# One wait for eight row gathers in place of one for two, in the gather queue of a graph network kernel

## The chip, the cores and the metric

The kernel runs on one core of one Trainium2 chip. The metric is device time in microseconds (us). A core has TensorE (PE; PEld is its weight load), VectorE (DVE), ScalarE (ACT), GpSimd (POOL) and SyncE (SP), which issues most DMAs. POOL issues the indirect DMAs here.

## The reference

Two layers of graph attention (4 heads of 32 features) over 12500 nodes, a residual and a layer norm, then one message passing layer with a segment maximum, a residual and a layer norm. The 212500 edges are sorted by destination. Cut to what matters:

```python
def gat_conv(x, edge_index, W, att_src, att_dst, bias):   # twice
    h = (x @ W).reshape(N, HEADS, HEAD_DIM)
    e = leaky_relu(a_src[src] + a_dst[dst])
    ex = jnp.exp(e - segment_max(e, dst)[dst])
    alpha = ex / (segment_sum(ex, dst)[dst] + 1e-16)
    return segment_sum(h[src] * alpha[:, :, None], dst) + bias
...
msgs = z[edge_dst] @ Wd + z[edge_src] @ Ws + edge_weight[:, None] * ww + bm
agg = segment_max(msgs, edge_dst)
return relu(z @ W1a + agg @ W1b + b1) @ W2 + b2
```

What both kinds of layer need is the row of a node table for each edge's source: a gather from HBM.

## The kernel before, in words

**Batches.** Edges lie in chunks of 128 (one edge in each partition), and 32 chunks make a batch: `CB = 32`, `NB = 52` batches. The kernel makes three passes over all batches, `l = 0, 1` for the attention layers and `l = 2` for the maximum. The tile `G` holds a ring of `RING = 5` batches. For each chunk POOL issues one indirect DMA (L650) that fetches 128 table rows (528 bytes each for l < 2, 512 bytes for l = 2) into `G[:, r, c, :]`, so a batch has 32 gathers and the kernel has 4992. Every engine runs its own program of the same form, `batches(engine, body)`: bodies 0 to 4 written out, 5 to 46 in a hardware loop of five bodies per turn, 47 to 51 written out. In the loop, wait values are computed in registers; in the written-out bodies they are constants.

**Selection.** Rows are summed into their destination tiles by matmuls with 0/1 matrices S, in units of 9 quads, one unit for a batch, three spare units at the end. A quad is two pairs, so a unit is 18 pairs, each of which is one `select_pair` on PE (four matmul records of L781) and increments `sel_done` by one. `quad(l, u, i)` is the running number of a quad, so `2 * quad(l, u, 0)` is the number of pairs done when unit `u` begins. DVE adds the results (L1386, L1391) into `acc`, ACT makes S (L1045, L1049).

**Order of the work in a body b for l < 2.** PE runs pairs 8 to 17 of unit b-1, with the expansion matmuls of unit b+4 (L748) and small turns of the softmax between them, then pairs 0 to 7 of unit b. DVE begins a body at L1408 (the first operation of `logits`, which waits for all 32 gathers of batch b). Later DVE multiplies the rows by their weights (L1458).

**Order for l = 2.** A body has eight steps of four chunks. PE turns the rows, DVE adds edge weights (L1627) and scans (L1633, the first scan of a body is taken as its start below), PE turns back. Pairs 12 to 17 of unit b-1 come in steps 0 to 2, pairs 0 to 7 of unit b in steps 3 to 6, and pairs 8 to 11 together in step 7. Body b starts with a wait for the 32 gathers of batch b.

**What the gathers wait for.** The gathers of batch b overwrite the ring slot of batch b-5, whose last reader is a selection. From batch 5 on, each second gather waits until `2 * quad(l, b-2, 0) + c // 2 - 3` pairs are done. So chunks 0 and 1 wait until 3 pairs before the end of unit b-3, chunks 6 and 7 for its end, chunks 30 and 31 for 12 pairs of unit b-2. For batches 0 to 4 the waits stand once per eight gathers; for l < 2 and batches 3 and 4 they are `2 * quad(l, b-2, 2*m - 4)`, for l = 2 and batches 2 to 4 `2 * quad(l, b-2, 2*m)`, with m = 0 to 3. POOL executes in order; between the waits and the gathers stands a `nop(nofuse=True)`.

SP loads everything else: difference rows (`xr`, 256 KB each), masks, slot tables, indices, edge weights.

Of the kernel before, what the change touches and what calls it, by code (L numbers as in the profile page):

```python
# [22 lines left out]
CB = 32  # L23
# [6 lines left out]
RING = 5  # L30
# [5 lines left out]
UQ = 9  # L36
# [28 lines left out]
def batches(eng, body):  # L65

    for b in range(RING):
        body(b, b, 0)
    with eng.Fori(1, NB // RING - 1) as it:
        for r in range(RING):  # L70
            body(RING * it + r, r, it)
    for b in range((NB // RING - 1) * RING, NB):
        body(b, b % RING, b // RING)
# [12 lines left out]
def tiles_of(g):  # L86

    return min(GT, NT - g * GT)
# [19 lines left out]
def gnn_program(nc, x, xt, dst_rows, dst_ends, dst_last, d_idx, d_ew, first, rest, out):  # L108
    with ExitStack() as ctx:
        def sb(name, shape, dt=F32):  # L110
            return ctx.enter_context(nc.sbuf_tensor(name, shape, dt))

        def sem(name):
            return ctx.enter_context(nc.semaphore(name))

        def sems(name, n):
            return [sem(f"{name}{i}") for i in range(n)]
# [18 lines left out]
        G = sb("G", [P, RING, CB, RW])  # L136
        acc = sb("acc", [P, NT, AW])
        isend = sb("isend", [P, NCH])
        idx = sb("idx", [P, RING, CB], I32)
# [117 lines left out]
        gathered, idx_in = sems("gathered", RING), sems("idx_in", RING)  # L257
        mask_in, sel_in, exp_in = sems("mask_in", RING), sems("sel_in", RING), sems("exp_in", RING)
        xr_in = sems("xr_in", 3)
        st_abs, st_made, ex_done = sem("st_abs"), sem("st_made"), sem("ex_done")  # L260
# [3 lines left out]
        s_abs, s_made, sel_done, acc_step = sem("s_abs"), sem("s_made"), sem("sel_done"), sem("acc_step")  # L264
# [23 lines left out]
        def landed(l, r, it):  # L288

            return it + 1 + l * B_OF[r]  # L290
# [5 lines left out]
        def quad(l, u, i):  # L296

            return l * NQ + UQ * u + i
# [13 lines left out]
        def part_of(g):  # L312

            return 0 if g < 8 else 1 if g < 16 else 2
# [257 lines left out]
        def pool_program(pool):  # L572
            pool.memset(ident[:, :], 0.0).then_inc(consts, 1)
            pool.wait_ge(consts, 1)
            pool.affine_select(out=ident[:, :], in_=ident[:, :], compare_op=ALU.not_equal, fill=1.0, base=0,
                               pattern=[[-1, P]], channel_multiplier=1).then_inc(consts, 1)
            pool.iota(f_all.rearrange("p (b c) -> p b c", c=CB), [[0, NB], [1, CB]], base=0, channel_multiplier=0,
                      allow_small_or_imprecise_dtypes=True).then_inc(consts, 1)
            pool.iota(gs[:, 2, 0:NB], [[UQ, NB]], base=0, channel_multiplier=0, allow_small_or_imprecise_dtypes=True).then_inc(consts, 1)
            pool.iota(gs[:, 6, 0:NB], [[CB, NB]], base=0, channel_multiplier=0, allow_small_or_imprecise_dtypes=True).then_inc(consts, 1)  # L580
            pool.iota(jval[:, :], [[P, JB]], base=0, channel_multiplier=1, allow_small_or_imprecise_dtypes=True).then_inc(consts, 1)
            pool.iota(iota_row[:, :], [[1, P]], base=0, channel_multiplier=0, allow_small_or_imprecise_dtypes=True).then_inc(consts, 1)
            pool.iota(neg_p[:, :], [[0, 1]], base=0, channel_multiplier=-1, allow_small_or_imprecise_dtypes=True).then_inc(consts, 1)

            def node_tables(g):
                n, w = tiles_of(g), g * GT
                rows = HT[:, g % 4, 0:n]
                pool.wait_ge(ht_made, NH + min(2 * g + 2, NH))
                cols = rows[:, :, 0:TW].rearrange("p t (h f) -> p t h f", h=HEADS)[:, :, :, 0:HD]
                add = bias2b.rearrange("p (h f) -> p h f", h=HEADS).unsqueeze(1).to_broadcast([P, n, HEADS, HD])  # L590
                pool.tensor_tensor(cols, cols, add, ALU.add)
                pool.tensor_copy(adst[:, w:w + n, :], rows[:, :, TW:RW]).then_inc(pooled, 1)

            def slot_rows():
                pool.wait_ge(cj_made, 1)
                for j in range(JB):
                    pool.indirect_dma_start(got_i[:, j, :], None, dst_rows,
                                            bass.IndirectOffsetOnAxis(ap=jsm[:, 1, j:j + 1].bitcast(I32), axis=0)).then_inc(grow_in, 16)

            def own_rows(phase, g):  # L600
                n, a = tiles_of(g), g * GT
                at = a - PARTS[part_of(g)][0]

                def alpha(k):
                    return w_a[:, k, at:at + n].unsqueeze(3).to_broadcast([P, n, HEADS, HD])

                mine = own[:, g % 3, 0:n].rearrange("p t (h f) -> p t h f", h=HEADS)[:, :, :, 0:HD]
                cells = acc[:, a:a + n, 0:TW].rearrange("p t (h f) -> p t h f", h=HEADS)[:, :, :, 0:HD]
                seen = (1 if phase == 1 else 3) * 16
                base = 0 if phase == 1 else 16 * (NG // 3 + (1 if g % 3 < NG % 3 else 0))  # L610
                if g == 0 or part_of(g) != part_of(g - 1):
                    pool.wait_ge(al_made, (phase - 1) * len(PARTS) + part_of(g) + 1)
                if phase == 2:
                    pool.tensor_tensor(cells, cells, alpha(0), ALU.mult)
                pool.wait_ge(own_in[g % 3], base + seen * (g // 3 + 1))
                pool.tensor_tensor(mine, mine, alpha(1), ALU.mult).then_inc(own_made, 1)

            def final_rows(g):
                n = tiles_of(g)
                rows = zb_in[:, g % 3, 0:n]  # L620
                pool.wait_ge(fin_in[g % 3], 32 * (g // 3 + 1))
                pool.tensor_tensor(rows, rows, b2b.unsqueeze(1).to_broadcast([P, n, HID]), ALU.add).then_inc(f_zb, 1)

            def edge_gathers(l, from_table, width):
                for n in range(4):
                    pool.wait_ge(stored[n], 16 * ((l + 1) * (NG // 4) + (l + 1 if n == 0 else 0)))
                if l == 2:
                    for n in range(2):
                        pool.wait_ge(zt_out[n], 16 * (NG // 2 + 1 - n))

                pace = (0, 0, 2, 8, 14, 18, 24, 30, 35, 36, 36, 0) + 8 * (0,)
                lag = 4 if l < 2 else 0

                def body(b, r, it):
                    pool.wait_ge(idx_in[r], 16 * landed(l, r, it))
                    pool.nop(nofuse=True)
                    if l == 0 and isinstance(b, int) and b == RING - 1:
                        pool.wait_ge(drel_out, 16)
                        pool.wait_ge(tp, 10)
                    for c in range(CB):  # L640
                        if c % 2 == 0 and (not isinstance(b, int) or b >= RING):
                            pool.wait_ge(sel_done, 2 * quad(l, b - 2, 0) + c // 2 - 3)
                            pool.nop(nofuse=True)
                        if c % 8 == 0 and isinstance(b, int) and b < RING:
                            m = c // 8
                            if l < 2 and pace[4 * b + m]:
                                pool.wait_ge(ex_done, quad(l, 0, pace[4 * b + m]))
                            elif b >= 2 and UQ * (b - 2) + 2 * m > lag:
                                pool.wait_ge(sel_done, 2 * quad(l, b - 2, 2 * m - lag))
                        pool.indirect_dma_start(G[:, r, c, 0:width], None, from_table,  # L650
                                                bass.IndirectOffsetOnAxis(ap=idx[:, r, c:c + 1], axis=0)).then_inc(gathered[r], 16)

                batches(pool, body)

            slot_rows()
            edge_gathers(0, table[0], TW)
            for g in range(NG + 2):
                if g < NG:
                    own_rows(1, g)
                if g >= 2:  # L660
                    node_tables(g - 2)
            edge_gathers(1, table[1], TW)
            for g in range(NG):
                own_rows(2, g)
            edge_gathers(2, ztable, HID)
            for g in range(NG):
                final_rows(g)
# [1126 lines left out]
```

## Time and profile before

| what | us |
|---|---|
| median of 3 runs | 9100.59 (9087.91 to 9113.61) |
| the profiled execution | 9087.91 |
| its span from first to last instruction | 9086.1 |
| around the span | 1.8 |

The three passes over the batches cover, roughly, 165 to 2960 us, 3200 to 6030 us and 6240 to 8960 us of the span; node work lies between and behind them. Granted TensorE clock over the span: 0.593 of full speed. In a row of a windows view each engine's busy time is followed by the number of its instructions that fall in the window.

### The profile page before, as it was taken

The numbers are of one execution on the slowest core, as the hardware profiler recorded it, in microseconds if no ns is written. First come the engines' busy times: TensorE is split into PE (matmuls) and PEld (weight loads), VectorE is DVE, ScalarE is ACT, GpSimd is POOL, SyncE is SP. The second block draws the span as 40 slices with busy tenths as digits, with TensorE's granted clock in tenths as the row PEclk, the third lists the DMA queues.
The fourth block names the chain that finished last, engine by engine and source line by source line (L and its number), as shares of the span: only waits on it lengthen the run. The fifth ranks groups of instructions, "written<-read, shape, count | busy, mean of one in ns | idle before, by whom it ended". The sixth has DMA issues, their size and how long they took to land.

```text
span 9086.1 us, 137238 instructions
## 1 busy us (share of the span) xinstructions
PE 5702.2 (63%) x25423; PEld 5085.4 (56%) x25423; DVE 4163.3 (46%) x11669; ACT 4687.4 (52%) x10637; POOL 4899.2 (54%) x5170
## 2 busy tenths in 40 slices
PE   6676776777666576777776667663545445444456
PEld 5666666666665566666666666652444444444445
DVE  3444444444444534444444444464445545445557
ACT  4555555555555555555555555563434444344447
POOL 5555555555554555555555555525655555555562
PEclk6555555555555755555555555565767777777679
DMA  6333333333332433333333333334445545454554
GB/s 189 83 89 87 87 85 83 85 89 88 85 86 65 108 98 84 84 84 84 85 88 83 86 83 87 85 101 136 131 121 133 128 127 133 126 128 127 133 134 138
DMA packets 807249, 939.82 MB, mean 103 GB/s; under 512 B 172408, under 2 KB 536258, under 8 KB 806210
## 3 DMA queue, kind: packets, MB, share of 16 engines
q1 hardware_dynamic: 645650, 591.93, 23.5%
q0 software_dynamic: 160256, 335.36, 16.4%
q8 instruction: 319, 5.23, 0.2%
q14 instruction: 592, 4.85, 0.2%
q10 hardware_dynamic: 432, 2.45, 0.1%
HBM read 879.78 MB, written 49.44 MB: 102 GB/s over the span
## 4 chain that ended last, share of the span: by engine, by line
PE 12%; another core or an unknown queue 11%; issue 11%; DVE 10%; DVEq 3%; ACT 2%; SPq 1%; DMA 0%; POOL 0%; ACTq 0%
PE bS L781 6%; DVE acc L1391 4%; DVE ch L1633 2%; PE bA L748 2%; DVE bA L1627 2%; PE bA L671 2%; PE bE L671 1%; DVEq L1391 1%; PE bM L671 1%; DVEq L1377 1%; ACT S L1045 0%; ACT st L1031 0%; DMA xr<-d_drel 0%; DVE acc L1386 0%
## 5 line engine op out<-in xcount | busy, mean ns | idle before, releaser
L650 POOL DMA_INDIRECT G<-table,idx x3328 | 3149.3, 946 | 2565.7 <-PE bS L781 1260.4
L781 PE MATMUL bS<-G,S 128*128 x11808 | 3018.6, 420 | 1239.2 <-DVE acc L1391 747.2
L781 PEld LDWEIGHTS bS<-G,S 128*128 128x128 f32 x11808 | 2538.9, 299 | 1573.7 <-issue 1547.3
L1045 ACT ACTIVATE S<-iota_row,nd 128x128 f32<-128x128 f32 x5904 | 1871.1, 388 | 1668.3 <-remote 1051.7
L1391 DVE TENSOR_TENSOR acc<-acc,bS 128x136 f32 (+1 forms) x5904 | 1725.7, 292 | 2179.4 <-remote 837.1
L748 PEld LDWEIGHTS bA<-adst,st 128*128 128x128 f32 x7872 | 1761.4, 326 | 947.5 <-issue 943.4
L748 PE MATMUL bA<-adst,st 128*128 x7872 | 1777.1, 348 | 810.2 <-ACT st L1035 408.3
L650 POOL DMA_INDIRECT G<-ztable,idx x1664 | 1573.9, 946 | 1140.7 <-issue 449.0
L1049 ACT ACTIVATE S<-S,one_col 128x512 f32<-128x512 f32 x1476 | 1065.7, 722 | 50.3 <-remote 1.5
L1386 DVE SCALAR_TENSOR_TENSOR acc<-bS,acc 128x132 f32 x984 | 289.7, 294 | 1549.7 <-PE bS L781 1057.6
L1031 ACT ACTIVATE st<-xr,neg_p 128x512 f32<-128x512 f32 x984 | 696.7, 708 | 230.6 <-DMA xr<-d_drel 161.6
L1035 ACT ACTIVATE st<-st,one_col 128x512 f32<-128x512 f32 x984 | 710.3, 722 | 31.9
L671 PE MATMUL bE<-ident,ch 128*128 128x128 f32 x936 | 241.8, 386 | 758.3 <-DVE ch L1633 613.2
L671 PEld LDWEIGHTS bE<-ident,ch 128*128 128x128 f32 x936 | 150.6, 194 | 805.6 <-DVE ch L1633 636.5
L1170 ACT ACTIVATE G<-bE 128x512 f32<-128x512 f32 x208 | 124.1, 596 | 802.8 <-remote 278.8
L1170 ACT ACTIVATE G<-bM 128x512 f32<-128x512 f32 x208 | 123.4, 593 | 797.5 <-remote 701.8
L1458 DVE TENSOR_TENSOR G<-G,bP 128x512 f32<-128x512 f32 x832 | 532.5, 682 | 3.7
L1633 DVE TENSOR_TENSOR_SCAN ch<-st,ch,bA 128x512 f32<-128x512 f32 x312 | 399.4, 1280 | 17.5 <-DVE bA L1627 7.4
L671 PE MATMUL bM<-ident,ch 128*128 128x128 f32 x936 | 228.3, 368 | 246.0 <-DVE ch L1633 154.3
L1055 ACT ACTIVATE bP<-ch 128x128 f32<-128x128 f32 x104 | 29.2, 281 | 671.5 <-issue 490.5
L671 PE MATMUL bA<-ident,G 128*128 128x128 f32 x1664 | 327.0, 339 | 69.4 <-DMA G<-ztable,idx 44.5
L671 PEld LDWEIGHTS bA<-ident,G 128*128 128x128 f32 x1664 | 270.9, 182 | 78.8 <-issue 74.6
(215 smaller groups left out, 2958.0 us busy)
## 6 DMA issues: line engine op xcount, KB each, us to landing
xr<-d_drel SPq DMA_DIRECT2D x984, 256.0 KB
xr<-in_ew SPq DMA_DIRECT2D x312, 256.0 KB
st<-d_neg SPq DMA_DIRECT2D x312, 256.0 KB
G<-table,idx POOLq DMA_INDIRECT x3328
G<-ztable,idx POOLq DMA_INDIRECT x1664
isend<-in_ew SPq DMA_DIRECT2D x104, 256.0 KB
isend<-d_neg SPq DMA_DIRECT2D x104, 256.0 KB
table<-G SPq DMA_DIRECT2D x48, 264.0 KB
```

The lines of the kernel that those rows point to most:

```text
L650: pool.indirect_dma_start(G[:, r, c, 0:width], None, from_table, bass.IndirectOffsetOnAxis(ap=idx[:, r, c:c + 1], axis=0)).then_inc(gather ...
L671: return pe.transpose(to, frm, ident[0:n, 0:n])
L748: mm = pe.matmul(bA[:, bass.ds(chunks[s], HEADS)], st[:, i % 3, s, :], adf[:, bass.ds(tiles[s], HEADS)], start=False, stop=True, skip_grou ...
L781: mm = pe.matmul(bS[k % 3][:, j * w:(j + 1) * w], S[:, i % 3, s, :], Gf[:, bass.ds(chunk_at[0][s], w)], start=True, stop=True)
L1031: act.activation(stf[i % 3], xrf[i % 3], ACT.Abs, bias=neg_p[:, 0:1]).then_inc(st_abs, 1)
L1035: act.activation(stf[i % 3], stf[i % 3], ACT.Relu, bias=one_col[:, 0:1], scale=-1.0).then_inc(st_made, 1)
L1045: step = act.activation(S[:, i % 3, s, :], iota_row[:, :], ACT.Abs, bias=nd[:, r, i * QS + s:i * QS + s + 1])
L1049: act.activation(flat, flat, ACT.Relu, bias=one_col[:, 0:1], scale=-1.0).then_inc(s_made, 1)
L1386: step(vec.scalar_tensor_tensor(rows, factor, 1.0, rows, ALU.add, ALU.mult))
L1391: step(vec.tensor_tensor(rows, rows, bank[:, j * w:j * w + cols], ALU.add))
L1458: vec.tensor_tensor(rows, rows, weights.unsqueeze(3).to_broadcast([P, SC, HEADS, HD]), ALU.mult).then_inc(v_made, 1)
L1633: vec.tensor_tensor_scan(ST[:, s % 2, :], mbuf[s % 4], bank, ST[:, 1 - s % 2, SC * P - 1:SC * P], ALU.add, ALU.max).then_inc(scanned, 1)
```

## The change

The 32 gathers of a batch from batch 5 on get four waits, one ahead of each eight, in place of sixteen, one ahead of each two. Group m waits for `2 * quad(l, b-2, 2*m)`, which is 4m pairs of unit b-2. The old value for chunk c is c//2 - 3 pairs, so with m = c//8 the new value equals the old one for the last two chunks of each eight (6 and 7: 0; 14 and 15: 4; 22 and 23: 8; 30 and 31: 12) and is 1, 2 and 3 pairs later for the other six. The waits of batches 0 to 4 stay as they are.

```diff
-                    for c in range(CB):
-                        if c % 2 == 0 and (not isinstance(b, int) or b >= RING):
-                            pool.wait_ge(sel_done, 2 * quad(l, b - 2, 0) + c // 2 - 3)
+                    for m in range(4):
+                        if not isinstance(b, int) or b >= RING:
+                            pool.wait_ge(sel_done, 2 * quad(l, b - 2, 2 * m))
                             pool.nop(nofuse=True)
-                        if c % 8 == 0 and isinstance(b, int) and b < RING:
-                            m = c // 8
-                            if l < 2 and pace[4 * b + m]:
-                                pool.wait_ge(ex_done, quad(l, 0, pace[4 * b + m]))
-                            elif b >= 2 and UQ * (b - 2) + 2 * m > lag:
-                                pool.wait_ge(sel_done, 2 * quad(l, b - 2, 2 * m - lag))
-                        pool.indirect_dma_start(G[:, r, c, 0:width], None, from_table,
-                                                bass.IndirectOffsetOnAxis(ap=idx[:, r, c:c + 1], axis=0)).then_inc(gathered[r], 16)
+                        elif l < 2 and pace[4 * b + m]:
+                            pool.wait_ge(ex_done, quad(l, 0, pace[4 * b + m]))
+                        elif b >= 2 and UQ * (b - 2) + 2 * m > lag:
+                            pool.wait_ge(sel_done, 2 * quad(l, b - 2, 2 * m - lag))
+                        for c in range(8 * m, 8 * m + 8):
+                            pool.indirect_dma_start(G[:, r, c, 0:width], None, from_table,
+                                                    bass.IndirectOffsetOnAxis(ap=idx[:, r, c:c + 1], axis=0)).then_inc(gathered[r], 16)
```

## Rows read from the trace of the kernel before

**Rows 1.** The page, its groups: the gathers of the attention passes.

```profile
L650 POOL DMA_INDIRECT G<-table,idx x3328 | 3149.3, 946 | 2565.7 <-PE bS L781 1260.4
```

**Rows 2.** First operation of each body in the loops of passes 0, 1, 2.

```profile
L1408 DVE TENSOR_TENSOR ch<-G,bA x41: 369/374/382, 478.4 to 2661.8; 128x128 f32<-128x128 f32 x41
...
L1408 DVE TENSOR_TENSOR ch<-G,bA x40: 368/374/383, 3511.8 to 5673.3; 128x128 f32<-128x128 f32 x40
...
L1633 DVE TENSOR_TENSOR_SCAN ch<-st,ch,bA x163: 1279/1280/1282, 7336.1 to 8748.9; 128x512 f32<-128x512 f32 x163
```

**Rows 3.** Gathers of batch 27, three runs without a gap, then two body starts.

```profile
L650 POOL DMA_INDIRECT G<-table,idx x14: 942/947/948, 1567.2 to 1583.5; - x14
...
L650 POOL DMA_INDIRECT G<-table,idx x2: 947/951/955, 1587.7 to 1589.0; - x2
...
L650 POOL DMA_INDIRECT G<-table,idx x24: 943/947/1011, 3093.8 to 3122.6; - x24
...
L1408 DVE TENSOR_TENSOR ch<-G,bA x2: 369/370/372, 1571.5 to 1625.8; 128x128 f32<-128x128 f32 x2
```

**Rows 4.** Windows in a run of 14, after it, and in a run of 24.

```profile
1567.00:1574.50 7.50, 5.84 (x21) 4.73 (x21) 5.72 (x19) 7.34 (x18) 5.67 (x6) 0.50 0.45 100
1574.50:1587.00 12.50, 6.40 (x23) 4.54 (x21) 1.76 (x6) 1.97 (x4) 7.57 (x8) 0.50 0.26 61
1587.00:1594.00 7.00, 5.96 (x26) 5.78 (x26) 5.22 (x20) 3.89 (x10) 3.79 (x4) 0.50 0.17 39
...
3112.00:3124.00 12.00, 0.87 (x5) 0.78 (x4) 0.00 (x0) 0.00 (x0) 8.84 (x10) 0.50 0.29 66
```

**Rows 5.** Windows over bodies: pass 0 bodies 1-2, 3, 47-49, 50; pass 1 bodies 1-2.

```profile
218.60:324.80 106.20, 70.26 (x310) 65.08 (x310) 45.93 (x149) 60.37 (x133) 60.52 (x64) 0.56 0.35 88
324.80:368.10 43.30, 37.11 (x156) 34.18 (x156) 23.05 (x75) 29.85 (x67) 18.47 (x20) 0.50 0.32 84
2715.80:2877.10 161.30, 113.38 (x464) 103.28 (x463) 69.05 (x223) 90.42 (x199) 90.70 (x97) 0.50 0.34 86
2877.10:2923.70 46.60, 28.94 (x133) 25.20 (x132) 22.91 (x76) 25.19 (x59) 11.80 (x13) 0.64 0.19 36
...
3255.30:3360.30 105.00, 74.20 (x310) 68.29 (x309) 45.85 (x150) 60.25 (x133) 60.53 (x64) 0.52 0.35 89
```

**Rows 6.** Two groups of gathers of batch 3 in pass 0.

```profile
L650 POOL DMA_INDIRECT G<-table,idx x8: 942/946/952, 219.5 to 228.3; - x8
...
L650 POOL DMA_INDIRECT G<-table,idx x8: 943/947/947, 231.1 to 239.9; - x8
```

**Rows 7.** Timeline of PE in body 3 of pass 1, which starts at 3360.3.

```profile
3373.98 1.14 PE L781 MATMUL bS<-G,S 128*128 x4
...
3383.15 2.21 PE L781 MATMUL bS<-G,S 128*128 x8
3386.72 2.21 PE L781 MATMUL bS<-G,S 128*128 x8
...
3397.91 2.33 PE L781 MATMUL bS<-G,S 128*128 x8 [2.38 <-DVE acc L1391]
```

**Rows 8.** Windows over bodies of pass 2: 1-2, 47-49, 50.

```profile
6325.00:6439.60 114.60, 52.93 (x280) 47.10 (x280) 52.94 (x109) 43.49 (x106) 65.89 (x71) 0.70 0.44 120
...
8748.80:8893.60 144.80, 74.44 (x424) 66.88 (x422) 79.66 (x164) 65.01 (x159) 90.91 (x97) 0.78 0.52 140
8893.60:8927.00 33.40, 20.16 (x136) 18.22 (x136) 25.12 (x52) 21.37 (x53) 2.99 (x4) 0.90 0.53 135
```

**Rows 9.** Pass 2: batch 3, then the last 16 gathers of batch 4 and a window in them.

```profile
L650 POOL DMA_INDIRECT G<-ztable,idx x32: 943/947/947, 6344.5 to 6386.6; - x32
...
L650 POOL DMA_INDIRECT G<-ztable,idx x32: 942/947/948, 6398.3 to 6440.4; - x32
...
L650 POOL DMA_INDIRECT G<-ztable,idx x16: 942/947/947, 6421.6 to 6440.4; - x16
...
6431.00:6443.00 12.00, 2.21 (x11) 2.11 (x11) 2.41 (x3) 0.00 (x0) 7.87 (x9) 0.60 0.23 61
```

## The prediction

> **What bounds the kernel now.** I read the granted clock first (one core, 0.593, nothing to compare), then the groups of the page. POOL gathers cost 946 ns each [rows 1], 32 for a body. The length of a body comes from the source view of its first operation: (2661.8 - 478.4)/40 = 54.6 us in pass 0, (5673.3 - 3511.8)/39 = 55.4 us in pass 1, and in pass 2, where the group has six scans a body, (8748.9 - 7336.1)/27 = 52.3 us [rows 2]. Gathers without a gap start every (1583.5 - 1567.2)/13 = 1.25 us [rows 3], so 32 of them need 40 us. POOL is therefore neither idle nor the bound: each body leaves it 12 to 15 us.
>
> The next view was windows inside one run of gathers, and there the real limit shows. In the first six gathers of a run of 14, ACT starts 18 instructions and DVE 19 in 7.5 us. In the next 12.5 us, until about 3 us after the run, ACT starts 4 and DVE 6, PE as many as before in 60% of the time, and with the run over, DVE is back at 20 in 7 us [rows 4]. In the run of 24, which holds no wait for selections at all, PE starts 5 matmuls and DVE and ACT none in 12 us, while POOL goes on at its rate [rows 3, 4]. So a long run of gathers nearly freezes the other engines from about its seventh gather until it has drained. I can't tell from this what resource it is; the size can be read from whole bodies.
>
> Bodies with fewer gathers give that size [rows 5, 8]. In pass 0, body 3 has 20 gathers and takes 43.3 us; bodies 47 to 49, the same code with 12 more in one run, take 161.3/3 = 53.8. In pass 2, body 50 has 3 gathers and takes 33.4 us; bodies 47 to 49 take 144.8/3 = 48.3. So gathers cost the others 0.5 us each on average, and what the change can move is this loss, by moving where runs begin and end.
>
> **The change part by part.**
>
> *Twelve waits and twelve nops less for a batch.* Worth nothing: the run of 24 has no such wait and starts a gather every (3122.6 - 3093.8)/23 = 1.25 us, the run of 14 has one for each two gathers and the same 1.25 [rows 3]. The waits are taken by the sequencer while the engine writes descriptors. If that cover were gone, POOL has its 12 us a body to hide it in. The end of a wait is at most earlier, so no loss either: 0.
>
> *The six earlier chunks of each eight start later.* Behind a waiting gather stand only POOL's later gathers. DVE's L1408 (pass 2: PE's first turn) waits for the last of them. Batch 27 had its last gather issued at 1589.0 and its body began at 1625.8, which is 36.8 us of room [rows 3]. The last two chunks of a batch keep their threshold; at worst they queue behind six more gathers, 7.5 us. Hidden: 0 for this. SP's `idx` load follows the landing, one body ahead: 0.
>
> *Runs are formed anew, attention passes.* The last wait of each eight decides. In body 3 of pass 1, from its start at 3360.3: pair 17 ends at 14.8, pair 3 at 28.6, pair 7 (halfway through the last group) at 38.7 [rows 7], and pair 11 at about 3 of the next body (an estimate: pairs come 3 to 4 us apart for two). Starts of eights are thus about 14, 10, 6 and 11 us apart in unfrozen time, and an eight takes 10 us to issue. So I expect runs of eight with short gaps in place of 8, 14, 4 and 6. The kernel before has bodies of just this kind: bodies 1 and 2, whose batches 3 and 4 wait once for eight, eight pairs earlier, which is the same cycle of distances begun at another place. Their groups are 8 with gaps near 2 us [rows 6], and they take 106.2/2 = 53.1 and 105.0/2 = 52.5 us, mean 52.8, with 32 gathers each [rows 5]. Against 53.8 for the written-out bodies of the old order that is -1.0. The loop bodies are 1.2 above those (mean 55.0), which I cannot assign; it may stay. Bounds for a body: -2.2 (all of it goes, 52.8) and +1.5 (the lower price of pass 2 below, if the new runs fall on worse places). I take -0.5, half of the measured gain, since the eights fall on other work than in bodies 1 and 2. Batches 5 to 51 are touched, 47 a pass: 94 x -0.5 = -47 us.
>
> *Runs are formed anew, pass 2.* Here pairs 8 to 11 follow each other in the last step, and pairs 6 and 7 come in the step before. The third eight is released by pair 7, the fourth by pair 11 one step later, and an unfrozen step is 33.4/8 = 4.2 us, less than the 10 us of an eight. So the third and fourth join into a run of 16, and then POOL idles until step 2 of the next body. Batches 3 and 4 have exactly the new rule already. Batch 4 ends in a run of 16 from 6421.6 to 6440.4, and in 6431 to 6443 PE starts 11 matmuls, DVE 3 instructions, ACT none [rows 9]. The POOL cycle from batch 3 to batch 4 is 6398.3 - 6344.5 = 53.8 us [rows 9] and bodies 1 and 2 take 57.3 (with 3 gathers more each) [rows 8], against 48.3 in the written-out bodies of the old order and 52.3 in the loop. Bounds for a body: 0 (if slower pairs in the loop split the 16), and 53.8 - 48.3 = +5.5; against the loop itself 53.8 gives +1.5. I take the middle of 1.5 and 5.5, +3.5: 47 x 3.5 = +165 us.
>
> *Sum.* -47 + 165 = +118 us. The profiled execution took 9087.9 us (span 9086.1 and 1.8 around it), so it would take 9206. It lies 12.7 below the median of the three, so the median to expect is 9218.
>
> **Rivals.**
>
> *Both kinds of pass lose.* For it: joined eights freeze longer than the old short runs of 2, 4 and 6. Against it: bodies 1 and 2 of the attention passes. Price: 94 x 1.5 + 165 = +306, 9407 us; with the upper bound of pass 2 (259) 9501.
>
> *It gets faster.* The mechanism: the run of 14 in each attention body (12.5 us of near standstill, rows 4) is cut to eights, and with it goes the surcharge of the loop. For it: 12 more gathers in one run cost body 3 to body 47 10.5 us [rows 5], 0.9 each, more than the average 0.5. Against it: the other 18 gathers were in runs too short to freeze much, and they grow to eights. Price: 94 x -1.0 to -2.2 is -94 to -207; it decides only if pass 2 stays near 0, below 1 us a body. Time 8894 to 9007, say 8950.
>
> *It does nothing.* The loss may go with the number of gathers, not with their order; then every body keeps its length, 9100 us. For it: bodies of different make differ little (53.1 and 53.8, rows 5). Against it: 48.3 and 57.3 in pass 2 [rows 8]. A row bears on the same case: with the run of 24 PE and ACT stand still [rows 4]. The Trainium skill says in SBUF — State Buffer, section Who interferes with whom, that PE and ACT never wait on anyone for a port, and that DMAs don't contend with engines. By that rule gathers are free for both, their order moves nothing, and the time stays 9100; the trace disagrees about the standstill, whatever its cause.
>
> **How the numbers follow.** Forecast (attention slightly better, pass 2 worse) 0.48, its own range 9078 to 9360 (94 x -1.0 + 71 at the low end, 0 + 259 at the high end). Both lose 0.18. Faster 0.22. Nothing 0.12. The range should leave out 2 in 10: 9000 to 9400 cuts most of the fast case, and the top of the case in which both lose. About 0.3%, 27 us, is what a measurement of this kernel can tell from no change. Slower: 0.45 of the forecast's 0.48 and the 0.18, 0.63. Same: 0.10 of the case without effect and 0.03 of the forecast, 0.13. Faster: 0.24.
>
> **What the profile after would show.** Gathers of a batch in runs of 8, 8, 8, 8 in the attention passes and 8, 8, 16 in pass 2; every gather still 946 ns and 1.25 us apart. L1408 in the loops at 54 to 55 us a body, L1633's group at 55 to 57. A window over gathers 10 to 16 of the run of 16 with next to no instruction of ACT and DVE. No new idle time of L1408 or of the first turn from gathers. I am wrong if the run of 16 splits in the loop (pass 2 then stays at 52), if the third and fourth eight join in the attention passes too (their bodies then go to 56 and more), or if a body's length does not follow the runs at all.

## The result, and the profile after

| kernel | us | runs |
|---|---|---|
| before | 9101.35 median (9087.91 to 9113.61) | 4 |
| after | 9694.77 median (9689.01 to 9705.95) | 4 |

The ratio is 1.0654, with a 95% interval of 1.0635 to 1.0672. The changed kernel is 593 us slower; the forecast was 118 us slower, and the range ended at 9400. The profiled execution took 9721.3 us, with a span of 9719.5 (before 9086.1) and a granted clock of 0.584 (before 0.593). A line of the changed kernel has a number one lower than before: the gathers are L649, the first operation of an attention body L1407, the scan L1632, the selection matmul L780.

First the groups of the page.

```profile
L649 POOL DMA_INDIRECT G<-table,idx x3328 | 3140.1, 944 | 3089.8 <-PE bS L780 1838.4
L1044 ACT ACTIVATE S<-iota_row,nd 128x128 f32<-128x128 f32 x5904 | 1871.2, 388 | 2337.5 <-remote 2032.9
```

A gather costs what it did ([rows 1]), so POOL is not slower at its work. It idles 3089.8 us ahead of the attention gathers, 524.1 more than before, and waits for PE's selections. PE for its part gets its S from ACT, and ACT idles 2337.5 us ahead of them.

Next, the source view of the first operation of a body: pass 0, pass 1, all attention bodies, then the loop and the whole of pass 2.

```profile
L1407 DVE TENSOR_TENSOR ch<-G,bA x41: 367/372/384, 501.0 to 2920.2; 128x128 f32<-128x128 f32 x41
...
L1407 DVE TENSOR_TENSOR ch<-G,bA x40: 369/372/383, 3804.3 to 6173.6; 128x128 f32<-128x128 f32 x40
...
L1407 DVE TENSOR_TENSOR ch<-G,bA x104: 367/372/384, 170.4 to 6505.8; 128x128 f32<-128x128 f32 x104
...
L1632 DVE TENSOR_TENSOR_SCAN ch<-st,ch,bA x163: 1279/1280/1281, 7890.0 to 9365.4; 128x512 f32<-128x512 f32 x163
...
L1632 DVE TENSOR_TENSOR_SCAN ch<-st,ch,bA x312: 1279/1280/1281, 6760.3 to 9581.5; 128x512 f32<-128x512 f32 x156
```

The same two whole-stage rows of before:

```profile
L1408 DVE TENSOR_TENSOR ch<-G,bA x104: 367/373/383, 164.9 to 5988.8; 128x128 f32<-128x128 f32 x104
...
L1633 DVE TENSOR_TENSOR_SCAN ch<-st,ch,bA x312: 1279/1280/1282, 6242.7 to 8948.0; 128x512 f32<-128x512 f32 x156
```

Against [rows 2] the loop body of pass 0 went from 54.6 to (2920.2 - 501.0)/40 = 60.5 us, that of pass 1 from 55.4 to (6173.6 - 3804.3)/39 = 60.8, that of pass 2 from 52.3 to (9365.4 - 7890.0)/27 = 54.6. The two attention passes, node work between them included, went from 5823.9 to 6335.4 us: +511.5. Pass 2 went from 2705.3 to 2821.2: +115.9. Together 627 of the 633 us by which the span grew.

Now the gathers of one body, number 22 of pass 0, which starts at 1470.8. The source view, one row for each run without a gap:

```profile
L649 POOL DMA_INDIRECT G<-table,idx x8: 940/944/945, 1457.0 to 1465.7; - x8
...
L649 POOL DMA_INDIRECT G<-table,idx x16: 938/944/947, 1469.6 to 1488.4; - x16
...
L649 POOL DMA_INDIRECT G<-table,idx x8: 940/944/947, 1501.7 to 1510.5; - x8
...
L649 POOL DMA_INDIRECT G<-table,idx x8: 940/944/950, 1518.0 to 1526.7; - x8
```

Here is the difference. The first row is the second eight of batch 23; its third and fourth have become one run of 16. In the loop of pass 0 this holds for all 40 bodies: 40 runs of 16 and 80 of 8. PE's timeline tells why, with two source views of the wait on POOL (L643), one for the third eight and one for the fourth.

```profile
1461.44 3.15 PE L780 MATMUL bS<-G,S 128*128 x12
1470.20 2.33 PE L780 MATMUL bS<-G,S 128*128 x8 [5.62 <-DVE acc L1390]
...
1473.13 2.46 PE L780 MATMUL bS<-G,S 128*128 x8 [0.38 <-issue]
...
L643 POOLq EVENT_SEMAPHORE  x1: 17/17/17, 1468.9 to 1468.9; - x1
...
L643 POOLq EVENT_SEMAPHORE  x1: 17/17/17, 1474.5 to 1474.5; - x1
```

The group at 1461.44 is pairs 6, 7 and 8, that at 1470.20 pairs 9 and 10, that at 1473.13 pairs 11 and 12. The third eight waits for pair 7. It ends at 1463.7, 6.7 us after the start of the second eight, but POOL's wait for it is over only at 1468.9, and the third eight starts at 1469.6. The fourth waits for pair 11, the first of its group, which ends at 1474.4. So it is free 4.8 us after the third began, and the third needs 10. When POOL comes to that wait it is long over. The two pairs themselves end 10.8 us apart, more than an eight takes; the eights join because the third was let go late. The windows view of the same run, its first 7.5 us, the rest to 3 us past its end, and what follows:

```profile
1469.60:1477.10 7.50, 6.52 (x25) 5.56 (x25) 5.14 (x20) 7.34 (x17) 5.65 (x6) 0.50 0.35 82
1477.10:1492.30 15.20, 5.27 (x22) 4.05 (x22) 0.06 (x1) 0.40 (x1) 9.44 (x10) 0.61 0.22 49
1492.30:1499.30 7.00, 4.42 (x19) 4.27 (x19) 5.29 (x20) 2.00 (x5) 0.00 (x0) 0.50 0.02 3
```

For 7.5 us all engines work. Then, for 15.2 us, DVE starts one instruction, ACT one, PE 22 matmuls, and POOL issues on at its rate. It is the standstill of [rows 4], 2.7 us longer. After it POOL in turn has nothing to do: pairs 15 to 17 could not be made meanwhile, and the next eight, which waits for pair 17, starts at 1501.7, after 12.4 us without a gather. So the body pays for the joined run first with the engines and then with POOL.

What the engines wait for in this time has long been done. PE writes the ends of the rows (L792), DVE's copy of them (L1424) waits for that alone:

```profile
1477.71 0.63 PE L792 MATMUL bM<-ident,ch 128*1 128x128 f32 x2
...
1492.24 0.28 DVE L1424 COPY m_row<-bM 1x128 f32<-1x128 f32 x1 [15.86 <-remote]
```

PE is through at 1478.3 and DVE starts at 1492.2, 13.9 us later; the copy itself takes 0.28 us. In the 40 loop bodies of pass 0 this distance is 10.7 to 15.3 us. The page has this copy among its costliest groups now; the second row is the same group (L1425) before.

```profile
L1424 DVE COPY m_row<-bM 1x128 f32<-1x128 f32 x104 | 29.0, 279 | 1328.7 <-remote 1320.2
...
L1425 DVE COPY m_row<-bM 1x128 f32<-1x128 f32 x104 | 28.6, 275 | 218.4 <-remote 188.8 <-PE bM L793 22.8 <-issue 6.8
```

DVE idles 1328.7 us ahead of the 104 copies, before 218.4. The trace's record of semaphore increments says the same of pairs 13 and 14, which end at 1479.6 and 1480.5: theirs stand at 1492.28 and 1492.34. So the freeze is, at these places, not slow work but a signal between engines that takes effect only when the run of gathers has drained. POOL's late wait for pair 7 is the same thing, in the freeze of the second eight.

Pass 2 shows what the prediction said: the source view of its body 22 (7999.9 to 8057.9), and windows in the run of 16.

```profile
L649 POOL DMA_INDIRECT G<-ztable,idx x8: 940/944/945, 8014.7 to 8023.5; - x8
...
L649 POOL DMA_INDIRECT G<-ztable,idx x8: 940/944/946, 8026.9 to 8035.6; - x8
...
L649 POOL DMA_INDIRECT G<-ztable,idx x16: 940/944/945, 8039.0 to 8057.7; - x16
...
8046.50:8060.50 14.00, 3.31 (x18) 3.12 (x18) 3.00 (x4) 0.00 (x0) 9.43 (x10) 0.62 0.22 55
```

### The profile page after: what moved, and what is told of

It reads as the page before. It is cut to its first block, busy times and chain, and to the rows that moved or that the text cites. A ratio compares the mean times of both kernels' runs of the same rounds, so it can differ in the third digit from the quotient of the medians.

```text
span 9719.5 us, 134226 instructions
## 1 busy us (share of the span) xinstructions
PE 5770.0 (59%) x25423; PEld 5143.8 (53%) x25423; DVE 4151.2 (43%) x11669; ACT 4687.6 (48%) x10637; POOL 4881.9 (50%) x5170
## 3 DMA queue, kind: packets, MB, share of 16 engines
q0 software_dynamic: 160256, 335.36, 15.8%
## 4 chain that ended last, share of the span: by engine, by line
another core or an unknown queue 30%; DVE 22%; issue 19%; PE 18%; DVEq 6%; ACT 5%; DMA 1%; SPq 0%; POOL 0%; ACTq 0%
DVE acc L1390 10%; PE bS L780 8%; PE bA L747 6%; DVEq L1390 2%; DVE bA L1626 2%; DVE acc L1385 2%; DVE ch L1632 2%; ACT st L1030 2%; ACT S L1044 1%; DVEq L1255 1%; PE bM L670 1%; DVE G L1457 1%; PE bA L670 1%; DVEq L1376 1%
## 5 line engine op out<-in xcount | busy, mean ns | idle before, releaser
L649 POOL DMA_INDIRECT G<-table,idx x3328 | 3140.1, 944 | 3089.8 <-PE bS L780 1838.4
L780 PE MATMUL bS<-G,S 128*128 x11808 | 2989.4, 419 | 1429.3 <-DVE acc L1390 1238.6
L780 PEld LDWEIGHTS bS<-G,S 128*128 128x128 f32 x11808 | 2545.1, 300 | 1722.0 <-issue 1696.6
L1044 ACT ACTIVATE S<-iota_row,nd 128x128 f32<-128x128 f32 x5904 | 1871.2, 388 | 2337.5 <-remote 2032.9
L747 PE MATMUL bA<-adst,st 128*128 x7872 | 1798.9, 350 | 891.2 <-issue 590.5
L649 POOL DMA_INDIRECT G<-ztable,idx x1664 | 1569.7, 943 | 1264.0 <-PE bS L780 556.4
L1424 DVE COPY m_row<-bM 1x128 f32<-1x128 f32 x104 | 29.0, 279 | 1328.7 <-remote 1320.2
L797 PE MATMUL bM<-one,carries 1*128 1x1 f32 x416 | 104.1, 350 | 626.9 <-DVE carries L1430 571.1
L797 PEld LDWEIGHTS bM<-one,carries 1*128 1x128 f32 x416 | 95.2, 315 | 635.9 <-DVE carries L1430 579.3
L1632 DVE TENSOR_TENSOR_SCAN ch<-st,ch,bA 128x512 f32<-128x512 f32 x312 | 399.4, 1280 | 17.5 <-DVE bA L1626 4.1
L670 PE MATMUL bM<-ident,ch 128*128 128x128 f32 x936 | 250.1, 397 | 258.6 <-DVE ch L1632 207.5
L1626 DVE SCALAR_TENSOR_TENSOR bA<-xr,c_rest,bA 128x512 f32<-128x512 f32 x312 | 234.3, 751 | 368.5 <-remote 208.7
```

The source lines that it names most:

```text
L670: return pe.transpose(to, frm, ident[0:n, 0:n])
L747: mm = pe.matmul(bA[:, bass.ds(chunks[s], HEADS)], st[:, i % 3, s, :], adf[:, bass.ds(tiles[s], HEADS)], start=False, stop=True, skip_grou ...
L780: mm = pe.matmul(bS[k % 3][:, j * w:(j + 1) * w], S[:, i % 3, s, :], Gf[:, bass.ds(chunk_at[0][s], w)], start=True, stop=True)
L1044: step = act.activation(S[:, i % 3, s, :], iota_row[:, :], ACT.Abs, bias=nd[:, r, i * QS + s:i * QS + s + 1])
L1632: vec.tensor_tensor_scan(ST[:, s % 2, :], mbuf[s % 4], bank, ST[:, 1 - s % 2, SC * P - 1:SC * P], ALU.add, ALU.max).then_inc(scanned, 1)
```

## The experiments

Each run stands beside runs of the kernel before on its own chip, and ratios go by those: the median of before was 9245, 9258 and 9251 us in the three sets, some 1.6% above the first chip, so body lengths of these runs are to be read against about 61.5 us for the changed kernel's attention bodies, not 60.5 (the run below that has the changed kernel's values in sixteen waits came to 61.4 in pass 0).

**The fourth eight waits longer.** If joining is the cause, moving one wait by two pairs must undo it. Numbers stand for pairs of unit b-2 by first chunk; the changed kernel has 0, 4, 8, 12.

```diff
-                            pool.wait_ge(sel_done, 2 * quad(l, b - 2, 2 * m))
+                            # pairs = {0: 0, 8: 4, 16: 8, 24: 14}
+                            pool.wait_ge(sel_done, 2 * quad(l, b - 2, 0) + pairs[c])
```

> Four waits as in the changed kernel, but the fourth eight waits for 14 pairs in place of 12. Theory J (joined runs): the loss of the attention passes comes from the third and fourth eight having joined into an unbroken run of 16 at the head of the body; parted, the attention bodies fall from 60.6 us to about 55 and those of pass 2 from 55 to about 52, so the whole takes 9000 to 9200 us. Theory L (lateness): gathers that start later make the body later; the fourth eight starts later still, so 9700 us or more. Theory W (waits): four waits a batch behave alike wherever they stand, 9695 us.

Measured: 8985.2 us, ratio 0.9718 [0.9684, 0.9753]: one number moved by 2 takes the kernel from 6.5% slower to 2.8% faster than before. The body starts of pass 0, then the third and fourth eight of body 22 (1360.0) from the source view:

```profile
L1411 DVE TENSOR_TENSOR ch<-G,bA x41: 368/373/381, 488.3 to 2667.5; 128x128 f32<-128x128 f32 x41
...
L653 POOL DMA_INDIRECT G<-table,idx x8: 939/945/949, 1358.8 to 1367.6; - x8
...
L653 POOL DMA_INDIRECT G<-table,idx x8: 941/944/945, 1371.3 to 1380.0; - x8
```

A body takes 54.5 us. The eights are 12.5 us apart from start to start, 2.4 us more than eight spacings of 1.25, and that gap is all that has changed at this place.

**Three controls: fours, sixteen waits, later waits.**

```diff
+                    # fours:         chunk c = 0, 4, ..., 28 waits for c // 2 - 2 pairs
+                    # sixteen waits: chunk c = 0, 2, ..., 30 waits for c // 8 * 4 pairs
+                    # later:         pairs = {0: 4, 8: 8, 16: 12, 24: 18}
```

> Eight waits a batch, one for four gathers, each for the old value of the fourth's pair (-2, 0, 2, 4, 6, 8, 10, 12 pairs). Theory J: runs break more often than with eights; between the two kernels, 9150 to 9400 us. Theory L: the mean delay is a third of that of the eights (1/2 pair for 3/2 pairs), so 9101 + 594/3 = 9300 us. Theory W: in proportion to the waits, 9101 + 594 x 8/12 = 9500 us.

> Sixteen waits and nops as in the kernel before, one for two gathers, but with the values of the changed kernel (0, 4, 8, 12 pairs, each four times over). Theories J and L: the values alone count, so 9695 us within 0.5%. Theory W: the number of waits counts, so 9101 us.

> Four waits for 4, 8, 12 and 18 pairs in place of 0, 4, 8 and 12: POOL starts its eights at the same four moments of a body, but each eight fetches chunks that are eight later, so all gathers of a batch start one eight later. Theory J: runs and gaps are those of the changed kernel, so 9695 us within 0.5%. Theory L: gathers come 10 to 15 us later, so slower, 9900 us or more, with new waits of the first instruction of a body for gathers.

Measured: fours 9157.1 us, 0.9892 [0.9853, 0.9932], with runs of 12, 8, 8 and 4 in a body; none of the theories had it faster than before, so their common picture of how fours fall was off. Sixteen waits with the changed kernel's values: 9863.2 us, 1.0649 [1.0603, 1.0696], the changed kernel's ratio. The number of waits and nops therefore does nothing; their values do everything. All waits four to six pairs later: 9850.8 us, 1.065 [1.061, 1.069]. Two eights join again, on the same pairs and so at the same place of the body, but now they are the second and third of a batch. The loss is the same, so lateness does nothing by itself.

**Waits spread by time, and waits that join twice.** The two kernels place the releases as evenly as pairs allow, and as badly.

```diff
+                    # even:      pairs = {0: 2, 8: 7, 16: 13, 24: 18}
+                    # two of 16: pairs = {0: 8, 8: 13, 16: 18}
```

> Four waits, for 2, 7, 13 and 18 pairs: by the places of the pairs in a body that is not held up, the eights are released about 10 us apart all round, where the kernel with the fourth eight at 14 pairs leaves distances of 14, 10, 9.5 and 8. Theory J (joined runs, gaps that are longer than the drain are lost): every eight stands alone with a gap of 2 to 3 us, attention bodies of 50 to 53 us, pass 2 unchanged at 50 us or up to 2 more; ratio to the kernel before 0.94 to 0.97. Rival P (only the place of the gathers beside the serial softmax chain counts): the eight at 13 pairs now starts in that chain, so not faster than with the fourth eight at 14, ratio 0.97 or more.

> Three waits: chunks 0 to 7 for 8 pairs, 8 to 15 for 13, 16 to 31 for 18, so that a joined run of 16 begins after pair 17 of a unit, 15 us after the start of an attention body, and not at its head. Theory J (the length of the unbroken run counts wherever it lies): attention bodies stay near the 60.6 us of the changed kernel, 58 to 62. Rival P (the place counts: the softmax chain lies at the head of the body): they fall to 55 or less, since the run lies beside DVE's multiplications by the weights.

Measured: even 8951.8 us, 0.9666 [0.9645, 0.9686]; inside the expected ratio, though its attention loop bodies took 54.0 us where 50 to 53 was expected. The written-out bodies, which wait on constants, took 49.3. The other kernel: 10356.2 us, 1.1187 [1.1163, 1.1211]. Its first two eights joined as well, so the loop of pass 0 has 70 runs of 16 and 20 of 8 where one run of 16 a body was meant, and it doesn't cleanly tell the length of a run from its place. Its bodies, with 1.75 runs of 16 each:

```profile
L1411 DVE TENSOR_TENSOR ch<-G,bA x41: 365/371/381, 512.0 to 3144.7; 128x128 f32<-128x128 f32 x41
```

That is 65.8 us a body, against 61.5 with one run of 16 and 54.5 with none: 6.5 us for each such run, where the single one costs 7.0.

**What a gather costs the others with.** Two kernels keep the changed kernel's waits and shrink the gathers from batch 5 on: eight rows of 128 (the index list is cut to match), or half of each row. Most of the data is then not fetched, a part of the computation left out.

```diff
+                            n = P if isinstance(b, int) and b < RING else 8
-                            pool.indirect_dma_start(G[:, r, c, 0:width], None, from_table,
+                            pool.indirect_dma_start(G[0:n, r, c, 0:width], None, from_table,
```

> The changed kernel, in which from batch 5 on each gather fetches 8 rows in place of 128 (the other rows of G keep old values, so this part of the computation is left out). It shows what all gathers together cost the other engines. Theory G (the work for a gather's rows, on POOL or in its DMA, freezes the others): attention bodies of 38 to 42 us, pass 2 of 33 to 36, ratio about 0.75. Rival N (each gather instruction costs the others a fixed amount, whatever its rows): bodies stay within 3 us of those of the changed kernel.

> The changed kernel, in which from batch 5 on each gather fetches 128 rows of half the length (264 or 256 bytes), at half the address, so the values are others and half of each row is left out. Theory B (bytes freeze the others, in the DMA engines or in memory): attention bodies fall by a third to a half of what the eight-row gathers save, 7 to 10 us. Theory D (the descriptors of the 128 rows and their writing count): bodies stay within 1.5 us of the changed kernel's 60.6 and 55.1.

Measured: 9859.0 us, 1.0648 [1.0626, 1.067] with eight rows; 9845.6 us, 1.0636 [1.0614, 1.0658] with half rows. The page's queue row of the changed kernel, then queue, gathers and body starts with eight rows:

```profile
q0 software_dynamic: 160256, 335.36, 15.8%
```

```profile
q0 software_dynamic: 160256, 52.51, 3.1%
...
L650 POOL DMA_INDIRECT G<-table,idx x3328 | 2860.6, 860 | 3464.1 <-issue 2320.8
...
L1408 DVE TENSOR_TENSOR ch<-G,bA x41: 368/372/384, 510.2 to 2961.9; 128x128 f32<-128x128 f32 x41
```

A sixth of the bytes and a sixteenth of the rows leave the loss where it was (61.3 us a body). What stayed is the number of gathers, and of the queue's packets: 160256 for 5008 indirect DMAs, 32 each. The gathers still start every 1.16 us. So neither rows nor bytes freeze the engines, but something that each gather costs whatever its size. The Trainium skill says in DMA: Bandwidth & Descriptors, section Why a DMA increments its semaphore by 16 and not by 1, that for a DMA from GpSimd all 16 engines post their semaphore increment, whatever the transfer's shape; the 32 packets at 8 rows and at 128 agree with it. That the increments are what freezes the engines is not shown.

**A pause in the changed kernel.** The cleanest test leaves all waits for pairs alone and makes POOL idle between the third and the fourth eight: it writes numbers into a tile that nobody reads.

```diff
                     for m in range(4):
...
+                        if m == 3:   # spare is 128 x 2560, in the second kernel 128 x 1024
+                            pool.iota(spare[:, :], [[1, 2560]], base=0, channel_multiplier=0,
+                                      allow_small_or_imprecise_dtypes=True).then_inc(paused, 1)
+                            pool.wait_ge(paused, NB * l + b + 1)
+                            pool.nop(nofuse=True)
                         for c in range(8 * m, 8 * m + 8):
```

> The changed kernel, and ahead of chunk 24 of each batch POOL writes 128x2560 numbers into a tile that nobody reads, some 2.7 us by the rate of the 128x1664 of the setup (1767 ns). Nothing else moves: the third eight starts on the same pair as in the changed kernel, the fourth only later. Theory J (the length of a run sets the freeze: the freeze begins after about seven gathers and is drained 3 us after the run): the run of 16 becomes two eights, attention bodies go from 60.6 to 54 to 56.5 us and pass 2 from 55.1 to 51 to 53.5, ratio to before 0.985 to 1.02. Theory P (what matters is on which work of the body the gathers fall, not how many follow each other): the gathers lie where they lay, bodies stay within 1.5 us of 60.6, ratio 1.05 to 1.08.

> As the run with the pause of 2.7 us, with 128x1024 numbers, some 1.1 us. Theory J with a store that only drains with time: the gap is shorter than the 3 us that a run takes to drain, so about a third to a half of the gain comes: attention bodies 57 to 59.5 us, ratio 1.02 to 1.05. If any gap at all resets the freeze, it equals the run with the longer pause; Theory P gives 1.05 to 1.08.

Measured: with the long pause 8948.0 us, 0.968 [0.9656, 0.9705], faster than any theory said; with the short one 9386.7 us, 1.0157 [1.0129, 1.0185], below its expected 1.02. The long pause, the source view of body 22 (1376.9): the iota between two eights, the body starts, then windows over the first eight's 7.5 us, the 5.2 us to the next, and on.

```profile
L651 POOL IOTA spare<- x1: 2283/2283/2283, 1385.4 to 1385.4; 128x2560 f32 x1
...
L656 POOL DMA_INDIRECT G<-table,idx x8: 940/943/947, 1375.7 to 1384.5; - x8
...
L656 POOL DMA_INDIRECT G<-table,idx x8: 940/944/971, 1388.5 to 1397.2; - x8
...
L1414 DVE TENSOR_TENSOR ch<-G,bA x41: 368/372/385, 504.2 to 2688.7; 128x128 f32<-128x128 f32 x41
...
1375.70:1383.20 7.50, 6.54 (x25) 5.59 (x25) 4.99 (x20) 7.34 (x17) 5.64 (x6) 0.50 0.36 82
1383.20:1388.40 5.20, 4.18 (x15) 2.71 (x15) 1.10 (x6) 1.30 (x5) 4.17 (x3) 0.50 0.16 39
1388.40:1395.90 7.50, 7.44 (x33) 7.17 (x33) 5.11 (x19) 1.06 (x3) 5.68 (x6) 0.50 0.21 52
```

And the short pause:

```profile
L651 POOL IOTA spare<- x1: 1003/1003/1003, 1479.9 to 1479.9; 128x1024 f32 x1
...
L1414 DVE TENSOR_TENSOR ch<-G,bA x41: 368/373/386, 501.4 to 2784.5; 128x128 f32<-128x128 f32 x41
```

The first window repeats that of the changed kernel to the instruction (25 matmuls, 20 of DVE, 17 of ACT). After it the freeze lasts about 5 us instead of 15, and in the second eight's first 7.5 us DVE is back at 19 instructions and PE at 33 matmuls. A gap of 0, 1.5 and 2.7 us between the two eights, beyond the usual 0.3, gives a body of 61.5, 57.1 and 54.6 us. With the long pause the distance from the end of L792's matmul to DVE's copy falls from a median of 13.9 us to 3.0. POOL did 2.3 us more work a body, and the kernel is 9% faster than without it.

**The attention passes alone.** Passes 0 and 1 get the new four waits, pass 2 keeps its sixteen.

```diff
+                            if l < 2:   # else the old wait for each second chunk
                                 pool.wait_ge(sel_done, 2 * quad(l, b - 2, 2 * m))
```

> One part of the change alone: passes 0 and 1 have the new four waits, pass 2 keeps the old sixteen. From body lengths of the two profiles (60.55 - 55.0 = 5.6 us for 94 bodies, and 2.7 us for 47 bodies of pass 2) the attention passes should give +525 us and pass 2 the other 127. Ratio to before 1.0654 - 127/9101 = 1.0515, between 1.046 and 1.057. If the loss came from pass 2 as the prediction had it, this run would be near 1.00 (the prediction's own number is -47 us, 0.995).

Measured: 9662.3 us, 1.046 [1.0432, 1.0487]. It is at the lower edge of what was expected, but far from the 0.995 of the prediction: 0.046 of the loss of 0.065 sits in the attention passes. The rest, 0.019 or 180 us, is more than the 116 us that the stages of the two traces differ by in pass 2. The stages of this run's trace put the other 60 us in pass 2 as well: its attention passes take 6420.4 us, as in the run with sixteen waits and the changed values (6440.8, on another chip), and its pass 2 takes 2675.1 against 2872.3 there. Why pass 2 with its old waits is shorter here than the 2705.3 of the kernel before stays open.

**The better values together.**

```diff
+                    pairs = {0: 2, 8: 7, 16: 13, 24: 18} if l < 2 else {0: 0, 8: 4, 16: 8, 24: 14}
```

> Four waits for a batch with the values that were the better ones of two earlier runs: 2, 7, 13 and 18 pairs of unit b-2 in the attention passes (54.0 us a body in the loop, 49.3 written out) and 0, 4, 8 and 14 in pass 2 (50.3 us a body, against 52.6 with 2, 7, 13, 18). The passes lie behind each other, so the gains add: 0.9666 less 47 x 2.2 / 9257 = 0.011, ratio to before 0.956, between 0.950 and 0.962. If the values of one pass act on the others (through buffers or queues between them), it stays at 0.966.

Measured: 8892.9 us, 0.9621 [0.96, 0.9642], the fastest of the study, 3.8% below the kernel before. The values of the two kinds of pass do not quite add (0.956 was expected): pass 2's loop came to (8539.8 - 7181.7)/27 = 50.3 us as hoped, and pass 0 kept its 53.5.

```profile
L1411 DVE TENSOR_TENSOR ch<-G,bA x41: 371/374/381, 479.5 to 2620.9; 128x128 f32<-128x128 f32 x41
...
L1636 DVE TENSOR_TENSOR_SCAN ch<-st,ch,bA x163: 1279/1280/1281, 7181.7 to 8539.8; 128x512 f32<-128x512 f32 x163
```

## Why the prediction was wrong

*Twelve waits and nops less, worth nothing.* Right: sixteen waits with the new values have the changed kernel's ratio, 1.0649 and 1.0654. The time of a gather, 944 ns, stayed too. (The run of 24 in [rows 3] lies at the head of pass 1; it isn't one of batch 27.)

*The six earlier chunks start later, hidden.* Right as far as tested: waits four to six pairs later still cost nothing by themselves, and "even", which waits longer than the changed kernel for every chunk, is faster than it.

*Runs in the attention passes, -47 us.* This step failed, and it carries the whole miss: the stage took +511 us. It had 6 us between the third and the fourth start, and it had the 10 us that an eight takes to issue. The sentence "So I expect runs of eight with short gaps" contradicts these two numbers: an eight that is released 6 us after a start queues behind ten, and joins. Pass 2 was worked out with exactly this comparison, a few lines on, and it was right there. With the comparison made, the outcome would have been right here too, but partly by luck, since the 6 us hold for the order before. In body 22 of the changed kernel the two pairs are 10.8 us apart. What makes the eights join is that the signal of pair 7 comes in the freeze of the second eight, so that the third starts late, and pair 11 ends 4.8 us after that start. The prediction had the freeze, but let it act on work only and not on the releases of the gathers.

What led away from it was the analogue, bodies 1 and 2 [rows 5, 6]. They were said to have "the same cycle of distances begun at another place". They don't. Their waits are eight pairs earlier, and a unit of 18 pairs is no multiple of four: -8, -4, 0 and 4 are the pairs 10, 14, 0 and 4 of the cycle, the changed waits 0, 4, 8 and 12. The short way from 8 to 12 at the head of a body is none of theirs. Their own way from 10 to 14 is only a little longer (7.8 us in body 1, against 6.0 for the short way in the kernel before), and a closer look at it gives the rule that was missing. Timelines of the kernel before: PE's selections in body 1, and POOL's first gathers of the first and the second eight of batch 3.

```profile
225.71 2.24 PE L781 MATMUL bS<-G,S 128*128 x8
...
234.34 2.32 PE L781 MATMUL bS<-G,S 128*128 x8 [0.83 <-DVE acc L1391]
...
219.50 0.94 POOL L650 DMA_INDIRECT G<-table,idx  x1 [4.55 <-PE bS L781]
...
231.11 0.95 POOL L650 DMA_INDIRECT G<-table,idx  x1 [1.91 <-remote]
```

The second eight needs pair 13, the first of the two at 225.71. It ends at 227.0, 2.5 us before POOL is through with the first eight (219.5 + 10 = 229.5). The second should start at once, and yet it starts at 231.1, 1.9 us after the end of the last gather. In body 22 of the changed kernel the pair came 4.8 us after the start of its eight, before the freeze, and there was no gap; here it came 7.5 us after it, within the freeze. I read this so: a release in the first 5 us joins the eights, and one that falls into the freeze reaches POOL only when the queue has drained, so the eights part by themselves.

The traces of the ten kernels with four waits and of the one with three bear this out, counted over their attention batches 5 to 51, for eights that follow a single eight and no pause. Where the pair ended 4.2 to 5.4 us after the start of the eight ahead, 475 of 480 joined; where it ended 6.4 to 7.8 us after it, none of 842 did, and POOL idled 2.5 to 4.2 us between the eights. It isn't the whole rule: at 7.8 to 9.3 us 63 of 321 joined after all, each of them in the first body of a turn of the hardware loop, and why is open. No experiment moved a release across the border in small steps. The two cases, 4.8 and 7.5 us, look almost alike; the bodies they lead to are 60.5 and 53 us long.

Bodies 1 to 3 still take 381.3 - 229.9 = 151.4 us in the changed kernel (149.5 before). They were a fair price for eights apart, as the 54.5 us with 14 in place of 12 shows, and no evidence that eights would be apart.

*Pass 2, +165 us.* Right in mechanism: 8, 8, 16 in the loop, and a standstill in the run of 16. The stage grew by 116 us. The bounds were +1.5 and +5.5 for a body; the loop came to +2.3 and the written-out bodies to (9527.3 - 9365.4)/3 = 54.0 us against 48.3, +5.7. The middle was taken for all, and most bodies lie in the loop.

*A reading on the way.* In [rows 4] PE starts 23 matmuls in 12.5 us after 21 in 7.5, two thirds of its rate, which isn't "as many as before in 60% of the time". Nothing in the sum uses it.

*The rivals.* "Both kinds of pass lose" is what happened, but its price, +1.5 us for an attention body, was a quarter of the +5.6 measured, since it was borrowed from pass 2 and not from the run of 16 itself. "It gets faster" was right that eights apart beat the old order (0.9718, 0.968), and wrong that this change makes them. By the rule cited from the Trainium skill (SBUF — State Buffer, Who interferes with whom), PE and ACT never wait on anyone; the prediction drew from it that gather order moves nothing. Ratios from 0.962 to 1.119 from the values of the waits alone speak against that conclusion, and not against the rule, which is about ports: DVE's copy in body 22 took its usual 0.28 us, and what made it 13.9 us late was a signal.

*The list of signs.* It held the right one: "if the third and fourth eight join in the attention passes too (their bodies then go to 56 and more)". That case had its two numbers on the page. As a rival it had a chance of 0.18, and 1.5 us a body as its price.

**Left open.** Why signals between engines take effect so late from some six gathers of a run on, until within 3 us of its last, and whether that accounts for all of the standstill: it was followed for one wait of DVE and for POOL's own. That it goes by gathers and not by rows or bytes is shown; fewer packets for a gather were not tried. Open too is why loop bodies are longer than written-out ones with much the same runs (53.5 us in the fastest kernel's pass 0, (2818.2 - 2670.2)/3 = 49.3 for its bodies 47 to 49).

## What to carry to other kernels

Before waits in front of a queue are coarsened, compare for each neighbouring pair of groups the time from the start of the first to the release of the second with the time that one group takes to issue; where the first is shorter the groups can join. A mean distance says nothing about it, and the distance between the two releases isn't enough if the first group is itself let go late: here 10.8 us between them, with 10 to issue, still gave a joined run. Where a long run of small DMAs harms others, a few microseconds without one in the middle are worth more than the order around them, even if the engine has to be given idle work to make them. An early part of the same trace is an analogue only if its waits fall on the same points of the cycle, not if they have the same spacing.

## What the runs showed of the hardware

- 128-row indirect DMAs from POOL, one each 1.25 us: the other engines work for the first 7.5 us, then nearly stop until about 3 us after the last (one DVE and one ACT instruction in 15.2 us of a run of 16).
- In that time engines wait for signals of work that is done: in 40 of 40 loop bodies of pass 0 DVE's L1424 starts 10.7 to 15.3 us after the PE matmul that it waits for has ended (with a pause of 2.7 us in the run, 0.2 to 4.4 us).
- A gap of 2.7 us after eight gathers gives nearly all of it back, 1.5 us about two thirds (54.6 and 57.1 us against 61.5).
- The effect is the same with 8 rows as with 128 (1.0648 and 1.0654) and with half the bytes (1.0636); a gather of 8 rows still occupies POOL for 860 ns of 944 and makes 32 packets.
- POOL's iota writes 128x2560 numbers in 2.28 us and 128x1024 in 1.00 us.
